# Whole-tile exps over four score banks, a ring of three banks, and another order of units in a decoder block

## What was changed

Score tiles take two of four banks each, so that the ring has three slots; one exp reads both banks of a tile and counts once. The plan puts whole projections and value projections after the second score tile of a step, right ahead of the value products, and pairs of max units between or beside score tiles; T, Z and Y move there too. The order of the max units and the pairs among them are set anew, as is where the ring starts for odd batches.

```diff
--- before.py
+++ after.py
@@ -59,8 +59,8 @@
 SHIFT = 64.0
 SHIFTS = float(np.full(2, SHIFT, np.float16).view(np.float32)[0])
 PBUF = 4
-RING = 4
-RING_AT = 3
+RING = 3
+RING_AT = 4
 KVW = 33
 SCALE = float(HD) ** -0.5
 EPS = 1e-5
@@ -101,7 +101,7 @@
 
 
 STORE_ORDER = (0, 1, 3, 2)
-END_SLOT = 3
+END_SLOT = 2
 END_UNITS = {2: "T", 4: "Z", 5: "Y"}
 X2T_STEPS = (2, 4, 6)
 FBUF = 4
@@ -109,20 +109,20 @@
 AHEAD = 2
 ROOT_UNIT = 4
 EARLY_M = 7
-U1_SHIFT = 3
+U1_SHIFT = 1
 LATE_STACK = 4
 PAIR_KINDS = ("T", "Z", "Y")
 VW = 48
-M_ORDER = ((3, 0), (0, 0), (4, 0), (1, 0), (5, 0), (2, 0), (6, 0), (0, 1), (4, 1), (3, 1), (1, 1), (5, 1),
-           (2, 1), (6, 1), (0, 2), (4, 2), (3, 2), (1, 2), (5, 2), (2, 2), (6, 2))
-PAIRS = (1, 3, 5, 7, 10, 12, 14, 17, 19)
+M_ORDER = ((0, 0), (4, 0), (3, 0), (1, 0), (5, 0), (2, 0), (6, 0), (0, 1), (4, 1), (3, 1), (1, 1), (5, 1),
+           (2, 1), (6, 1), (0, 2), (4, 2), (1, 2), (5, 2), (3, 2), (2, 2), (6, 2))
+PAIRS = (0, 3, 5, 7, 10, 12, 14, 16, 19)
 SHARED = MB // 2
-PLAN = ((("M1", "M1", "M1", "K2"), ("M1", "M1"), ()),
-        (("M1", "M1", "V"), ("M1", "M1"), ("T",)),
-        (("M1", "K2", "M1", "M1"), (), ("M1", "M1")),
-        (("K2", "Z"), (), ("X",)),
-        (("M2", "V"), ("M2", "M2"), ("Y",)),
-        (("M2", "M2", "V", "M2", "M2"), (), ()))
+PLAN = ((("M1", "M1"), ("M1", "K2"), ("M1", "M1")),
+        (("M1", "M1"), ("V",), ("M1", "M1")),
+        (("M1", "M1"), ("M1", "K2"), ("M1", "M1")),
+        ((), ("K2", "T"), ("X",)),
+        (("M2", "M2"), ("M2", "V", "Z"), ()),
+        (("M2", "M2"), ("V", "Y"), ("M2", "M2")))
 O_COPY = (0, 1)
 
 
@@ -721,13 +721,11 @@
                                          bias=w("bq")).then_inc(qh_done, 1)
 
                 def exp(b, t):
-                    for half in range(2):
-                        k = 2 * t + half
-                        act.wait_ge(s_ready, b * 2 * KT + k + 1)
-                        if half == 0:
-                            wait_past(act, pv_done, b * KT + t - PBUF + 1)
-                        nc.scalar.activation(probs[0:KP, t % PBUF, half * 2 * GC:(half + 1) * 2 * GC],
-                                             scores[k % RING_AT][0:KP, 0:2 * GC], ACT.Exp, scale=SCALE).then_inc(p_ready, 1)
+                    act.wait_ge(s_ready, b * 2 * KT + 2 * t + 2)
+                    wait_past(act, pv_done, b * KT + t - PBUF + 1)
+                    at = 2 * (t % 2)
+                    nc.scalar.activation(probs[0:KP, t % PBUF, :].rearrange("p (h n) -> p h n", h=2),
+                                         psum[0:KP, at:at + 2, 0:2 * GC], ACT.Exp, scale=SCALE).then_inc(p_ready, 1)
 
                 def v_copy(n, i, u, bank):
                     act.wait_ge(ready["V"], n * 3 + i + 1)
@@ -992,11 +990,11 @@
                         pe.wait_ge(k_stacked, (b + 1) * 96)
                         pe.wait_ge(qd_ready, b + 1)
                         pe.wait_ge(m_placed, (b + 1) * 64)
-                    wait_past(pe, p_ready, b * 2 * KT + 2 * t - 1)
+                    wait_past(pe, p_ready, b * KT + t - 1)
                     for g in range(G):
                         for half in range(2):
                             rows = slice(HALF * half, HALF * half + HALF)
-                            mm = nc.tensor.matmul(scores[(2 * t + half) % RING_AT][:, g * PAIR:(g + 1) * PAIR],
+                            mm = nc.tensor.matmul(scores[2 * (t % 2) + half][:, g * PAIR:(g + 1) * PAIR],
                                                   k_stack[u][rows, g, t * KP:t * KP + P],
                                                   q_diag[u][rows, g * PAIR:(g + 1) * PAIR], start=True, stop=True)
                             if g == G - 1:
@@ -1009,7 +1007,7 @@
                     if t == 0:
                         pe.wait_ge(v_done, b * 3 + 3)
                         wait_past(pe, o_copied, b)
-                    pe.wait_ge(p_ready, b * 2 * KT + 2 * t + 2)
+                    pe.wait_ge(p_ready, b * KT + t + 1)
                     for j in range(G):
                         at = j * GC
                         v = (t * G + j) * VW
@@ -1137,7 +1135,7 @@
                 body(B - 1, last, 1, False, False, True, held_by(B - 2, last, 0, False, True, True))
 
 
-                pe.wait_ge(p_ready, B * 2 * KT)
+                pe.wait_ge(p_ready, B * KT)
                 for k in range(UNITS + PROJECT_LAG):
                     if k in END_UNITS:
                         unit(END_UNITS[k], 0, B // 2 - 1, 0, ring[END_SLOT], None)
```

## The program it belongs to

```python
# B=32, N=56 queries, S=1500 context rows, D=128, H=16 heads of 8
def _L0_xattn_ref(q, k, v, Wq, bq, Wk, bk, Wv, bv, Wo, bo):
    qh = (q @ Wq.T + bq).reshape(bs, -1, H, DK).transpose(0, 2, 1, 3)
    kh = (k @ Wk.T + bk).reshape(bs, -1, H, DK).transpose(0, 2, 1, 3)
    vh = (v @ Wv.T + bv).reshape(bs, -1, H, DK).transpose(0, 2, 1, 3)
    scores = jnp.einsum('bhqd,bhkd->bhqk', qh, kh) / math.sqrt(DK)
    attn = jax.nn.softmax(scores, axis=-1)
    out = jnp.einsum('bhqk,bhkd->bhqd', attn, vh)
    concat = out.transpose(0, 2, 1, 3).reshape(bs, -1, D)
    return concat @ Wo.T + bo

    x = _layernorm(x + _L0_attn_ref(x, ...), axis=-1)
    x = _layernorm(x + _L0_xattn_ref(x, ctx_1024, ctx_1024, ...), axis=-1)
    x = _layernorm(x + _L0_ffn_ref(x, ...), axis=-1)
```

## Baseline

| | before |
|---|---|
| median of three runs | 761.14 us |
| profiled execution, its own time / its span | 762.96 us / 761.2 us |
| busy, share of the span: TensorE matmul / weight load | 682.0 us, 90% / 442.5 us, 58% |
| VectorE / ScalarE / GpSimd | 582.1 us, 76% / 549.7 us, 72% / 470.1 us, 62% |
| 300 to 450 us: TensorE, VectorE, ScalarE busy of 150 us | 147.21, 123.05, 125.67 us |
| granted TensorE clock, 300 to 450 us | 1.00 of full speed |
| chain that ended last | TensorE 63%, VectorE 13%, issue 10%, ScalarE 8% |

### Profiler output for the unedited kernel

One profiled execution on the slowest core, in us unless ns is written; L12 is line 12 of the kernel. 1 busy time (PEld: TensorE's weight loads), 2 busy tenths in 40 slices (PEclk: granted clock), 3 DMA queues, 4 the chain that ended last, 5 costly groups with the idle time before them and its releaser, 6 DMA issues.

```text
span 761.2 us, 33311 instructions
## 1 busy us (share of the span) xinstructions
PE 682.0 (90%) x12468; PEld 442.5 (58%) x12468; DVE 582.1 (76%) x1139; ACT 549.7 (72%) x1123; POOL 470.1 (62%) x507
## 2 busy tenths in 40 slices
PE   6778876898799999999999999999999999987883
PEld 3556541465466666666666666666666666655552
DVE  4768857777587888888878877887888787883597
ACT  4436633687688888888888888888888888886751
POOL 6512183466666777777776677767676767622564
PEclk9889976899999999999999999999999999999997
DMA  7201124668668677877787878678787778860001
GB/s 213 82 3 41 42 87 58 122 142 173 140 125 159 141 149 151 172 164 152 147 157 147 160 141 157 142 144 156 157 176 152 144 146 159 129 112 3 3 0 49
DMA packets 39404, 93.18 MB, mean 122 GB/s; under 512 B 7880, under 2 KB 14536, under 8 KB 39368
## 3 DMA queue, kind: packets, MB, share of 16 engines
q1 hardware_dynamic: 39368, 92.69, 60.6%
HBM read 66.06 MB, written 26.54 MB: 122 GB/s over the span
## 4 chain that ended last, share of the span: by engine, by line
PE 63%; DVE 13%; issue 10%; ACT 8%; DMA 2%; SPq 1%; POOL 1%; ACTq 0%; DVEq 0%; POOLq 0%
PE psum L972 13%; PE psum L999 12%; PE psum L1016 11%; PE psum L960 9%; PE psum L1022 8%; DVE mx L1270 4%; ACT probs L729 4%; PE psum L952 4%; DMA q_diag<-mT 2%; PE psum L887 1%; PE psum L980 1%; DVE k_stack L1408 1%; ACT k L749 1%; PE psum L872 1%; ACT probs L701 1%
## 5 line engine op out<-in xcount | busy, mean ns | idle before, releaser
L1270 DVE TENSOR_REDUCE mx<-psum 128x1 f32<-128x500 f32 x672 | 421.5, 672 | 109.8 <-PE psum L972 106.6
L729 ACT ACTIVATE probs<-psum 125x448 f32<-125x448 f32 x768 | 376.3, 544 | 91.2 <-PE psum L999 87.9
L972 PE MATMUL psum<-kh,q_max 64*128 64x500 f16 (+1 forms) x672 | 149.4, 386 | 10.9 <-DVE mx L1270 9.2
L999 PE MATMUL psum<-q_diag,k_stack 64*128 64x112 f16 x3072 | 143.4, 213 | 14.8 <-issue 6.1
L1016 PE MATMUL psum<-probs,v_ext 125*32 125x112 f32 x3072 | 150.0, 267 | 3.4 <-issue 3.4
L1022 PE MATMUL psum<-probs,v_ext 125*32 125x112 f32 x3072 | 145.4, 261 | 0.0
L999 PEld LDWEIGHTS psum<-q_diag,k_stack 64*128 64x128 f16 x3072 | 90.6, 95 | 85.5 <-ACT probs L729 49.7
L560 POOL CAST kh<-k 128x500 f16<-128x500 f32 x96 | 57.9, 603 | 128.8 <-ACT k L749 126.4
L548 POOL TENSOR_TENSOR c_hl<-c_in,c_hl 128x500 f16<-128x500 f32 x96 | 110.3, 1149 | 7.7
L566 POOL TENSOR_TENSOR kl<-k,kh 128x500 f16<-128x500 f32 x96 | 106.5, 1137 | 0.2
L1016 PEld LDWEIGHTS psum<-probs,v_ext 125*32 125x32 f32 x3072 | 74.3, 109 | 34.1 <-issue 25.2
(11 more groups left out here) (143 smaller groups left out, 688.5 us busy)
## 6 DMA issues: line engine op xcount, KB each, us to landing
k_stack<-k_halves SPq DMA_DIRECT2D x192, 187.5 KB, 6.2
c_in<-ctx_in SPq DMA_DIRECT2D x32, 750.0 KB, 5.3
k_halves<-kh SPq DMA_DIRECT2D x32, 375.0 KB, 5.8
k_halves<-kl SPq DMA_DIRECT2D x32, 375.0 KB, 6.2
q_stack<-q_halves SPq DMA_DIRECT2D x32, 64.0 KB, 2.3
q_diag<-mT SPq DMA_DIRECT2D x64, 0.8 KB
q_diag<-mT SPq DMA_DIRECT2D x64, 0.1 KB
out<-x_all SPq DMA_DIRECT2D x8, 112.0 KB
```

The lines of the kernel that those rows point to most:

```text
L729: nc.scalar.activation(probs[0:KP, t % PBUF, half * 2 * GC:(half + 1) * 2 * GC], scores[k % RING_AT][0:KP, 0:2 * GC], ACT.Exp, scale=SCALE ...
L972: last = nc.tensor.matmul(bank[:, 0:CH], q_max[u][rows, r * P:(r + 1) * P], kh[u][rows, c * CH:(c + 1) * CH], start=True, stop=True)
L999: mm = nc.tensor.matmul(scores[(2 * t + half) % RING_AT][:, g * PAIR:(g + 1) * PAIR], k_stack[u][rows, g, t * KP:t * KP + P], q_diag[u][ro ...
L1270: dve.tensor_reduce(mx[:, r * KC + c:r * KC + c + 1], bank[:, 0:CH], AX.X, ALU.max).then_inc(mx_done, 1)
```

## Timing with the edit

The kernel now needs 10.7% more time.

The changed kernel takes 840.52 us in the median of ten runs (837.82 to 844.71), the kernel before beside it 759.34 us: a ratio of 1.107, 95% interval 1.104 to 1.111. The profiled execution took 838.79 us, its span is 837.0 us.

A forecast was written before the change was run, and what follows sets the result against it. The prediction took TensorE and VectorE as tied together by the ring: waits of 4.4 us a batch, minus 0.5 already there and 0.7 for switches, is 3.2 us, times 30 is 96 us on 761 us. Forecast 855 us, range 815 to 885.

The forecast's parts named there:

- the walk through the ring: One batch with three slots: 0.35 us from matmul to maximum, 0.67 us each maximum, 0.12 us back; TensorE waits 4.4 us.
- The balance before: Steady stretch before: TensorE nearly gapless, tied by the ring to VectorE; batch 17.55 us, 14.1 us of it 21 maxima.
- The waits: TensorE before pairs, projections and later value units: about 4.4 us a batch, against some 0.5 us with four slots.
- both late value units: The two later value units of a batch: TensorE stands 0.5 us before them, waiting for a ring slot.
- The restarted slots: First pair of a batch: TensorE stands about 1.4 us in even batches (maximum two units back), 0.7 us in odd.
- The sum: Net loss a batch: 4.4 - 0.5 - 0.7 = 3.2 us, times 30 is 96 us, on 761 us.
- The switches of tile shape: TensorE: from 25 to 27 switches a batch down to 19, about 0.1 us each; 0.7 us less, 21 us over 30.
- The joined exp: ScalarE: two exp halves of 544 ns become one, shortening its work, but ScalarE isn't the last to end.
- The way to the other side: Rival: other waits spread the units, the ring never holds TensorE, switches and exps come back whole: 740 us; faster 0.07.

## Looking back

### Why the prediction was right: the walk through the ring

TensorE writes its "units" (pairs of score products whose row maxima VectorE takes, key projections, value projections) into a ring of PSUM banks, and a bank is free again once its reader is done. The main cause: with three slots instead of four in this ring, TensorE has to wait for VectorE's row maxima before it may write the next unit. When those waits were taken away and the new plan, the joined exps and as many maxima of the same size (of a constant tile in SBUF) were left, the changed kernel fell from 840.5 to 733.5 us, below the 755.9 us of the kernel before on that chip. The ring of three by itself, in the kernel before, took 814.1 us where 757.7 us stood beside it. The rest, some 33 us, came with the new order of the units in that ring: the changed kernel with the old order took 805.7 us.

Point by point:

- **The balance before.** I took TensorE as nearly gapless and VectorE as its partner at 21 maxima a batch. That held: TensorE waited 2.9 us for maxima in 300 us before and 38.0 us after. I put what the four slots leave at 0.5 us a batch: with the maxima halved, two batches of the kernel before went from 35.2 to 34.2 us, 0.5 us each.
- **The waits.** I walked one batch with 0.35 us from a matmul to its maximum, 0.67 us a maximum and 0.12 us back, and came to 4.4 us. The terms as I listed them add up to 4.95 us in even and 4.25 us in odd batches, 4.6 us in the mean, so the sum had a slip of 0.2 us. Read off starts in the trace after, an even batch loses 1.28 us at the first pair, 0.50 us at the first projection, 0.72 and 0.79 us at the pairs of steps 1 and 2, 0.49 us at the second projection and 0.41 us at a value unit: 4.2 us. An odd batch loses 4.0 us. Not all of them end with a maximum: the first projection of even batches waits last for GpSimd, which splits the context into two f16 parts (0.34 us in the waits, 2.4 us in 300 us).
- **Two of its terms were off.** I gave a wait to both late value units; one has none (in the timeline it follows its score group after 0.29 us). And in odd batches the first pair of step 4 waits 0.73 us for ScalarE's copy of a projection, which I had not seen. The two nearly cancel, which is luck and no merit of the walk.
- **The restarted slots.** I expected 1.4 us in even and 0.7 us in odd batches at the first pair, from the slots' order between two bodies. The trace has 1.28 and 0.51 us, and with slots that run on from odd to even batches the kernel took 827.5 us, 12 us less by the ratios. Two batches then take 40.7 us where they took 41.4 us, 11 us over 15 such rounds.
- **The sum.** A batch grew from 17.55 to 20.66 us, 3.1 us (I had 3.2). Over 30 batches that is 93 us, and 81 us were measured. Most of the rest lies in the first batches, where the kernel before stood several times for another reason and so did not run at its steady 17.55 us; the views below show it. I had multiplied the steady loss by all 30 batches. So the centre of 855 us was 14 us high.
- **The switches of tile shape.** I counted 25 to 27 a batch before, 19 after, at 0.1 us each, 0.7 us together. The timelines have 26 and 19. Behind a pair or a score group the next group of the same shape usually starts after 0.21 to 0.23 us, one of another shape after 0.29 to 0.32 us, before and after. Behind the short last matmul of a value projection another shape starts after 0.15 us, so the price isn't the same everywhere. The saving by itself wasn't isolated: the changed kernel without the held slots needs 16.89 us a batch, 0.66 us less than the kernel before, but the kernel before has 0.5 us of waits for maxima in it, and the other about 0.3 us for ScalarE's copies (4.5 us and 9 times 0.15 us over 17.8 batches). That leaves an estimate of 0.5 us for seven switches. The Trainium skill, TensorEngine Tiling (Array Packing), section Key Properties, says that a change of tiling mode drains TensorE; the steps of 0.29 against 0.22 us here agree with it.
- **The joined exp.** I held that ScalarE isn't the last to end. It saves 172 ns a tile (916 against 2 x 544 ns). Two halves in a row overlap in part, so the busy time of the exps fell by less than 384 such savings: from 376.3 to 342.7 us, and ScalarE's as a whole by 16 us. With the old plan in the changed kernel (1.064 of the kernel before) the joined exps and the fourth score bank together stand about 7 us better than the ring of three alone (1.073), within the noise. No gain of theirs on the path is shown.
- **The way to the other side**, that other waits spread the units so that the ring holds nobody, did not come true. Its time of 740 us for a ring that holds nobody was close to what the kernel without the held slots took (733.5 us).

Maxima by stretch (VectorE busy, count, then the granted clock of TensorE, DMA share, GB/s), the kernel before and then the changed one:

```profile
131.40:280.00 148.60, 103.33 (x165) 0.95 0.71 144
280.00:430.00 150.00, 112.83 (x180) 1.00 0.80 155
```

```profile
129.50:280.00 150.50, 95.04 (x156) 0.99 0.65 138
280.00:430.00 150.00, 93.19 (x152) 0.99 0.64 130
```

In the first stretch of the cross attention the kernel before needs 18.9 us a batch (148.6 us for 165 / 21), the changed kernel 20.3 us. There the change costs 1.35 us a batch and not 3.1: over 7.6 batches some 13 us less loss, about the difference between 93 and 81 us. TensorE of the kernel before (first column of its two stretches, busy us) was idle for 13.1 us of the first and for 3.1 us of the next:

```profile
131.40:280.00 148.60, 135.50 (x2703) 86.16 (x2702) 112.07 (x207) 113.38 (x237) 94.70 (x106) 0.95 0.71 144
280.00:430.00 150.00, 146.91 (x3060) 95.90 (x3061) 121.60 (x224) 126.01 (x266) 109.82 (x122) 1.00 0.80 155
```

Most of that is four stops:

```profile
150.90 0.22 PE L999 MATMUL psum<-q_diag,k_stack 64*128 64x112 f16 x2 [2.25 <-issue]
177.87 0.37 PE L999 MATMUL psum<-q_diag,k_stack 64*128 64x112 f16 x8 [1.39 <-issue]
191.91 0.29 PE L960 MATMUL psum<-WvH,c_hl 128*128 128x128 f16 x2 [2.38 <-issue]
207.43 0.38 PE L999 MATMUL psum<-q_diag,k_stack 64*128 64x112 f16 x8 [2.44 <-issue]
```

That is 8.5 us in which TensorE waited for nothing that the profile shows; the changed kernel's longest such stop in this stretch is 0.28 us. The lower granted clock of 0.95 is in part what followed such stops, and not the main loss: TensorE's busy time for a batch is about 17.2 us in both stretches. The kernel without the held slots has such stops too (2.42 and 3.36 us), so they don't belong to the ring of four. What causes them stays open, and each kernel has one profiled execution.

The new plan made the ring's waits worse. With the old plan in the changed kernel TensorE waited 27.0 us for maxima in 300 us (19.0 + 8.0), with the new one 38.0 us: the new plan puts two pairs within 0.44 us of TensorE's time, so four maxima, 2.7 us of VectorE's work, ask for three slots. It also brings waits that the old plan hasn't: 4.1 us for ScalarE's copy and 2.4 us for GpSimd. The same bunching is harmless when no slot is held (733.5 us). Waits of the changed kernel with the old plan:

```profile
PE psum L970 <- DVE mx L1268: 19.0, 39, 0.7
PE psum L950 <- DVE mx L1268: 8.0, 15, 0.5
```

A faster VectorE is not the cure that the word "VectorE-bound" suggests. With maxima over half the columns (412 instead of 671 ns) the changed kernel still took 785.1 us. A slot's round trip is matmul to maximum 0.36 us, the maximum, and 0.05 to 0.12 us back. The two ways alone, 0.41 to 0.48 us, use up the 0.43 us that TensorE has to do in between, so a wait for one maximum is about as long as the maximum. To halve the maxima is then to halve the waits: it gave back 55 us of the 107 us that went with the held slots.

### What to carry to other kernels

The number of buffers between two engines is a term of the sum: walk one round with producer latency, reader time and hand-over, and compare the round trip with the producer's own work until it needs that slot again. Here a few lines of such arithmetic came within 0.4 us of the 4.2 and 4.0 us that a batch lost, with one wait too many and one missed. Where every round loses the same, look whether the first rounds run like the others before you multiply. A bank taken from a ring that was just deep enough cost 56 us here, and an exp shorter by 0.17 us a tile on an engine with slack gave nothing clear of the noise; units that came in bursts made the shallow ring cost more. To price a ring, let the producer ignore the reader while the reader does the same work elsewhere: that is the ceiling of what a deeper ring can give.

### What the runs showed of the hardware

- Two exps of 448 columns took 544 ns each, one of 896 took 916 ns: 0.83 ns a column and 172 ns fixed (544 - 448 x 0.83). The Trainium skill, ScalarE: Activation LUTs, section Rules for kernel authors, gives about 0.83 ns an element, which agrees, and about 0.3 us for each instruction whose bias is a pointer operand. These exps pass no bias, and the rows show 0.17 us for them; the activation with a bias at line 749 of the kernel before took 679 ns for 500 columns, which by 0.83 ns a column leaves 0.26 us.
- A maximum over 500 f32 columns took 671 ns from PSUM and 665 ns from SBUF, over 250 columns 412 ns: the source made no difference worth naming.
- In the kernel before, TensorE stood still for 2.25 us up to 150.90 us and then worked again. From 152 to 155 us its granted clock was 0.50 of full speed, the lower of its two levels (1.2 and 2.4 GHz), and a score group of 8 matmuls took 0.58 us there; at 156.49 us it took 0.37 us.

```profile
152.00:155.00 3.00, 3.00 (x52) 2.04 (x51) 1.95 (x4) 1.70 (x4) 2.32 (x4) 0.50 0.93 298
152.64 0.58 PE L999 MATMUL psum<-q_diag,k_stack 64*128 64x112 f16 x8
156.49 0.37 PE L999 MATMUL psum<-q_diag,k_stack 64*128 64x112 f16 x8
```
